# Two attention layers that score all head pairs twice: sums gathered by half batch, maxima split on VectorE, reciprocals later, visits placed anew

### What does this kernel compute?

```python
# L0, per batch: x [256, 512], context [256, 512], 16 heads of 16
q, k, v = conv1x1(Wq, x), conv1x1(Wk, ctx), conv1x1(Wv, ctx)   # each [16, 16, 512]
attn = softmax(einsum('bhdi,bhdj->bhij', q, k) * 16 ** -0.5)   # [16, 512, 512] a batch
out = einsum('bhij,bhdj->bhdi', attn, v).reshape(B, 256, 512)
return conv1x1(Wo, out) + bo[None, :, None] + x
# L2, per batch, with biases on q, k, v and a mask on the keys
attn  = softmax(where(kv_mask, (q * 0.25) @ k, -inf))
mean, ex2 = attn @ v, attn @ (v * v)
std = sqrt(relu(ex2 - mean * mean))
return (masked_instance_norm(x, mask) * std + mean) * mask
```

### What was edited?

- Third layer: the softmax sums go to DRAM by half batch, right behind the half's rows, each half with its own semaphore `gathered[half]`; before, one DMA for the whole batch was issued after the last half.
- The `hi` part of the maxima is copied by VectorE (before: ScalarE), which then subtracts for the `lo` part. VectorE handles its pieces at the slot of their visit (before: one unit later).
- VectorE takes the reciprocals at unit 11 (before 7). In the third layer `clip`, the square roots and `normalize` move from units 19, 21, 23 to 21, 24, 26.
- GpSimd splits `q1` and `k1` ahead of `join` and the moments; SyncE issues the reciprocals after `k0`'s parts.
- `VISITS` are placed anew in both layers.

```diff
     if l2:
-        VISITS = {1: "O O", 4: "q0", 7: "O O O O", 10: "k0", 13: "O", 15: "q1", 18: "O m1", 19: "O O", 22: "O O", 25: "O O", 28: "k1",
-                  31: "O O", 34: "O O", 37: "O O", 40: "O", 42: "m0 O", 45: "v0", 48: "v1a O O", 51: "O O", 54: "O O", 56: "v1b",
-                  59: "O O", 62: "O O"}
+        VISITS = {0: "O", 3: "O", 5: "q0a", 7: "q0b", 10: "O O O O m1", 13: "k0", 15: "O O", 18: "O O", 21: "O",
+                  23: "q1", 26: "k1", 29: "O O O", 32: "v0", 33: "O O", 36: "O O", 39: "O O", 42: "O O", 44: "m0 O",
+                  46: "v1", 48: "O", 51: "O O", 54: "O O", 57: "O O", 60: "O", 62: "O"}
     else:
-        VISITS = {2: "O", 4: "q0a", 7: "q0b", 10: "O", 12: "m1 O", 15: "k0a", 17: "k0b", 20: "O O", 23: "q1a", 25: "q1b", 28: "O O",
-                  31: "k1", 34: "m0 O O", 37: "v0a", 39: "v0b", 42: "O O", 45: "v1a", 47: "O", 50: "v1b", 52: "O", 55: "y0",
-                  58: "O O", 61: "y1", 63: "O"}
+        VISITS = {2: "O", 3: "q0", 6: "k0", 9: "q1", 12: "O m1", 14: "O", 16: "k1a", 19: "O", 22: "O", 24: "k1b",
+                  27: "v0", 30: "O O", 33: "O", 35: "v1a", 38: "v1b", 40: "O", 43: "m0 O", 46: "y0", 49: "O", 51: "O",
+                  54: "O", 56: "O", 59: "y1", 61: "O", 63: "O"}
...
                     if l2:
+                        ge(sp, compact_in, 16 * b)
                         for s in range(2):
                             sp.dma_start(o_scr[:, 4 * half:4 * half + 4, s, :], oT[64 * s:64 * s + 32, 4 * half:4 * half + 4, :]).then_inc(o_out[half], 16)
+                        sp.dma_start(sum_scr[8 * half:8 * half + 8].rearrange("(r s) n -> s r n", s=2), oT[32:P:64, 4 * half:4 * half + 4, :]).then_inc(gathered[half], 16)
...
-                        sp.dma_start(sum_scr.rearrange("(r s) n -> s r n", s=2), oT[32:P:64, :, :]).then_inc(gathered, 16)
-                        sp.wait_ge(gathered, 16 * (b + 1))
+                        for half in range(2):
+                            sp.wait_ge(gathered[half], 16 * (b + 1))
...
                 part("q0", n + 2)
-                if l2:
-                    part("k0", n + 2)
-                    reciprocals(n - 1)
-                    maxima_out(n, 1)
-                else:
-                    maxima_out(n, 1)
-                    reciprocals(n - 1)
+                maxima_out(n, 1)
                 load_x(n + 3)
                 maxima_in(n, 1)
-                if not l2:
-                    part("k0", n + 2)
+                part("k0", n + 2)
+                reciprocals(n - 1)
...
                 act.wait_ge(filled, no + 1)
-                if what[0] == "m":
-                    ge(act, max_written[i], 32 * m)
-                    act.activation(max_hi[:, i, :], G[0:32, 0:P], ACT.Copy).then_inc(mhi_put[i], 1)
-                elif what[0] in "qk":
+                if what[0] in "qk":
...
                 if b and g % (OG // 2) == 0:
                     act.wait_ge(o_out[g // (OG // 2)], 32 * b)
-                    if l2 and g == 0:
-                        act.wait_ge(gathered, 16 * b)
+                    if l2:
+                        act.wait_ge(gathered[g // (OG // 2)], 16 * b)
...
                 if what[0] == "m":
+                    dve.wait_ge(filled, no + 1)
+                    ge(dve, max_written[i], 32 * m)
+                    dve.tensor_copy(max_hi[:, i, :], G[0:32, 0:P]).then_inc(mhi_put[i], 1)
                     dve.wait_ge(mhi_put[i], m + 1)
...
                     for at, what, m in pieces_of(n):
-                        if at // 2 == u - 1 and on_dve(what):
+                        if at == v and on_dve(what):
                             piece(what, m)
...
-                    if exists(n - 1) and u == 7:
+                    if exists(n - 1) and u == 11:
                         dve.wait_ge(compact_in, 16 * n)
...
                 split("k0", n + 2)
+                split("q1", n + 2)
+                split("k1", n + 2)
                 if exists(b):
                     join(b)
...
-                split("q1", n + 2)
-                split("k1", n + 2)
```

More of the change, by code:

```diff
@@ L893, in pair_layer @@
         scored2, expd, weighed, o_moved = (sem(n) for n in ("scored2", "expd", "weighed", "o_moved"))
-        o_out = [sem(f"o_out{i}") for i in range(2)]
-        gathered, compact_in, inverted, rec_out, rinv_in, att_in, normed = (
-            sem(n) for n in ("gathered", "compact_in", "inverted", "rec_out", "rinv_in", "att_in", "normed"))
+        o_out, gathered = ([sem(f"{n}{i}") for i in range(2)] for n in ("o_out", "gathered"))
+        compact_in, inverted, rec_out, rinv_in, att_in, normed = (
+            sem(n) for n in ("compact_in", "inverted", "rec_out", "rinv_in", "att_in", "normed"))
         res_in, y_raw, y_put, stored = (sem(n) for n in ("res_in", "y_raw", "y_put", "stored"))
@@ L1295, in _ @@
                             unload(m, part // (WEIGHS // OG))
-                        if at == v and what != "O" and part == of - 1 and not (l2 and what[0] == "v"):
+                        if at == v and what[0] != "m" and what != "O" and part == of - 1 and not (l2 and what[0] == "v"):
                             piece(what, m)
@@ L1305, in _ @@
                             act.activation(sq[:, t, :], x_res[:, t, :], ACT.Square, accum_out=small[:, 1, t:t + 1]).then_inc(squares, 1)
-                    if l2 and exists(n - 1) and u == 21:
+                    if l2 and exists(n - 1) and u == 24:
                         act.wait_ge(clipped, n)
@@ L1372, in _ @@
             for n in range(-1, BATCHES + 1):
-                for u in range(UNITS):
-                    if exists(n + 1):
+                for v in range(2 * UNITS):
+                    u = v // 2
+                    if v % 2 == 0 and exists(n + 1):
                         dve.wait_ge(scored1, UNITS * (n + 1) + u + 1)
@@ L1379, in _ @@
                     for at, what, m in pieces_of(n):
-                        if at // 2 == u - 1 and on_dve(what):
+                        if at == v and on_dve(what):
                             piece(what, m)
-                    if exists(n - 1) and u == 7:
+                    if v % 2 == 0:
+                        continue
+                    if exists(n - 1) and u == 11:
                         dve.wait_ge(compact_in, 16 * n)
@@ L1389, in _ @@
                             variance(n - 1)
-                        if u == 19:
+                        if u == 21:
                             clip(n - 1)
-                        if u == 23:
+                        if u == 26:
                             normalize(n - 1)
```

### What does the profiler show before the change?

The page is one execution under the profiler, slowest core; times in us unless marked ns, Lnnn a source line. Parts: engine busy times, 40 slices in busy tenths (PEclk is TensorE's granted clock), DMA queues, the critical chain, the costliest instruction groups (busy, mean ns, idle before and its releaser), DMA issues. The chain is left out here.

```text
span 4336.1 us, 57443 instructions
## 1 busy us (share of the span) xinstructions
PE 3847.6 (89%) x19776; PEld 2685.9 (62%) x19776; DVE 2236.8 (52%) x4724; ACT 1606.3 (37%) x3017; POOL 789.4 (18%) x441
## 2 busy tenths in 40 slices
PE   7999769999899997969999899997969988848996
PEld 2333248888688886858888688886823333235663
DVE  5666355555555555345555555555355666322331
ACT  2666632232323233132233323233126565613342
POOL 2121121111211112121111211112122232220000
PEclk7999879999899998979999899998979999969998
DMA  6676221110101101031110201101065655246663
GB/s 180 174 187 167 90 86 44 44 44 5 64 22 44 44 5 61 19 101 44 44 44 5 64 22 44 44 5 61 19 191 142 163 156 145 67 146 149 158 158 94
DMA packets 258936, 362.82 MB, mean 84 GB/s; under 512 B 29200, under 2 KB 139184, under 8 KB 258240
## 3 DMA queue, kind: packets, MB, share of 16 engines
q1 hardware_dynamic: 239200, 341.96, 28.2%
q10 hardware_dynamic: 19584, 18.88, 1.3%
HBM read 255.59 MB, written 105.17 MB: 83 GB/s over the span
## 5 line engine op out<-in xcount | busy, mean ns | idle before, releaser
L1377 DVE TENSOR_REDUCE l_nmax<-l_R 128x2 f32<-128x1024 f32 x512 | 608.5, 1221 | 370.9 <-PE l_R L1171 370.3
L1884 ACT ACTIVATE l_probs<-l_S,l_nmax 128x257 f32<-128x257 f32 x512 | 244.0, 477 | 1066.4 <-DVE l_nmax L1991 1066.4
L1292 ACT ACTIVATE l_pT<-l_R 128x1024 f32<-128x1024 f32 x512 | 508.2, 1024 | 223.0 <-PE l_R L1182 218.5
L1991 DVE TENSOR_REDUCE l_nmax<-l_S 128x1 f32<-128x257 f32 x512 | 214.4, 419 | 244.7 <-PE l_S L1814 241.7
L1814 PE MATMUL l_S<-l_k,l_q 128*128 128x257 f32 x1024 | 305.9, 380 | 3.7 <-DVE l_q L1973 3.7
L1476 PE MATMUL l_G<-l_wv_hi,l_ctx_hi 128*128 128x256 f32 x1024 | 300.6, 294 | 0.0
L1171 PE MATMUL l_R<-l_ks,l_qs 48*128 48x512 f32 (+1 forms) x1024 | 240.4, 476 | 64.2 <-ACT l_pT L1292 33.4
L1477 PE MATMUL l_G<-l_wv_lo,l_ctx_hi 128*128 128x256 f32 x1024 | 284.1, 277 | 0.0
L1478 PE MATMUL l_G<-l_wv_hi,l_ctx_lo 128*128 128x256 f32 x1024 | 283.9, 277 | 0.0
L1832 PE MATMUL l_V<-l_pT,l_v 128*128 128x256 f32 x1024 | 265.0, 381 | 3.3 <-DVE l_pT L2005 3.3
L1930 POOL TENSOR_TENSOR l_wq_lo<-l_raw_wq,l_wq_hi 128x1024 fp32r<-128x1024 f32 x32 | 76.4, 2388 | 1046.3 <-ACT l_wq_hi L1870 1046.3
(11 more groups left out here) (208 smaller groups left out, 8264.9 us busy)
## 6 DMA issues: line engine op xcount, KB each, us to landing
l_parts<-l_hi SPq DMA_DIRECT2D x128, 256.0 KB, 4.0
l_qs<-l_parts SPq DMA_DIRECT2D x64, 384.0 KB
l_ks<-l_parts SPq DMA_DIRECT2D x64, 384.0 KB
l_parts<-l_lo SPq DMA_DIRECT2D x64, 256.0 KB, 5.8
l_o_rows<-l_oT SPq DMA_DIRECT2D x64, 256.0 KB, 8.6
l_raw_wk<-in_L_xattn_wk_dram SPq DMA_DIRECT2D x32, 512.0 KB
l_raw_wv<-in_L_xattn_wv_dram SPq DMA_DIRECT2D x32, 512.0 KB, 6.9
l_raw_wq<-in_L_xattn_wq_dram SPq DMA_DIRECT2D x32, 512.0 KB
```

The lines of the kernel that those rows point to most:

```text
L1292: act.activation(pT[:, k % NP, :, :], ring[ring_at["E", n, u] % RING][:, :, :], ACT.Exp, scale=SCALE).then_inc(expd, 1)
L1377: dve.tensor_reduce(nmax[:, hp // 4, hp % 4, :, qt], ring[ring_at["S", n + 1, u] % RING][:, :, :], AX.X, ALU.max, negate=True)\
L1884: act.activation(probs[:, s % 4, :], S[s % 2][:, 0:KEYS], ACT.Exp, bias=nmax[:, s % 4:s % 4 + 1], accum_out=rsum[:, s % 4:s % 4 + 1]).then ...
L1991: dve.tensor_reduce(nmax[:, s % 4:s % 4 + 1], S[s % 2][:, 0:KEYS], AX.X, ALU.max, negate=True).then_inc(maxed, 1)
```

### How fast was the old version?

| | value |
|---|---|
| median of 3 runs | 4347.68 us (4335.28 to 4351.23) |
| profiled execution | 4337.9 us, span 4336.1 us |
| TensorE matmul busy, whole span | 3847.6 us, 89% |
| VectorE busy | 2236.8 us, 52% |
| ScalarE busy | 1606.3 us, 37% |
| GpSimd busy | 789.4 us, 18% |
| mean granted TensorE clock | 0.935 |

### What happened to the run time?

Faster: a run takes 1.5% less time than it did.

The changed kernel takes 4280.75 us, the median of 4 runs (4269.32 to 4289.01), against 4344.66 us for the kernel before, measured beside it (4 runs, 4335.28 to 4351.23). The ratio is 0.9853, with a 95% interval of 0.982 to 0.9885. The forecast was 4310 us with a range of 4282 to 4336, so the time lies 1.25 us under the range.

A forecast was written before the change was run, and what follows sets the result against it. TensorE was taken to set the pace in both layers, so only its idle time could be won: 28 (third layer) + 14 (first) - 4 (new waits) = 38 us off 4348, so 4310 us, between 4282 and 4336.

The forecast's parts named there:

- the price of the first layer: First layer: later reciprocals and one engine for the maxima win 3.4 us a batch, 27 us in 8, 14 counted.
- two waits: First layer: TensorE waits 7.3 us for VectorE, held in four reciprocals, and 5.1 us for the maxima to leave G.
- The halving: First layer: of 27 us expected in 8 batches, the forecast counted only 14 us.
- the change can only win back idle time: Both layers: almost no TensorE work is removed, so only its idle time, 5 to 7 us in 70, can be won.
- 4 us lost in new waits: New places: the rest should be even, with 4 us lost as VectorE now waits for its pieces at their slot.
- The third layer: 28 us forecast: Third layer: earlier half sums and later weighings remove TensorE's 5.2 us a batch; 36 us in 7 batches, 28 counted.
- The wait of ScalarE for the DMA of the sums: Third layer: ScalarE's first unload waits 21.6 us in three waits; exps queue behind and TensorE waits 15.6 us.
- way to the other side: Third layer: moments end after clip's new slot, costing 5 us in each of 8 batches; 4360 us; chance of slower 0.06.

### Why was the prediction wrong?

**The direction was right and the waits were named rightly; the sum was short.** 38 us were forecast off 4348; 63.9 us came (4344.66 to 4280.75), and 62.6 us in the spans of the two traces. By layers the forecast was 32.7 us short on the first and 16.7 us over on the third. That the total came as near as it did is luck, as the two errors partly cancel.

**The step that failed is the price of the first layer: 14 us forecast, 46.7 us measured in the traces.** The forecast named two waits: VectorE stands in the reciprocal of the softmax sums until their DMA has landed, and TensorE waits for VectorE; and TensorE waits for the maxima to leave the PSUM tile `G`. It priced them at 3.4 us a batch from the idle time charged to TensorE, 27 us in all, and counted half. The main cause of the measured gain is the reciprocals' place, at unit 11 and not 7. In a kernel with all of the change but the first layer's new visits, putting them back to unit 7 in that layer alone made five middle batches 26.4 us longer (285.7 against 259.3 us); the layer's end went from 498.8 to 534.9 us, of which 2.3 us lie ahead of the first reduction. The price was too small by three things:

- The halving. The forecast counted 14 of 27 us without a reason for this layer. No other wait took the place of those removed: VectorE was busy 197 us and ScalarE 192 us in the 262.7 us of the middle batches, and TensorE had 0.7 us of idle time left, where it had 22.4 us before.
- A wait left out. The maxima held TensorE up twice a batch, 6.4 us at each of two pieces in five batches, and the forecast had one of the two. With the 8.8 us for VectorE the waits come to 4.3 us a batch, 35 us in 8 batches.
- The clock. The forecast said that the change can only win back idle time. But the same matmuls ran faster too: 4.5 us of the 26.2 us that the middle batches gained are shorter busy time, with the granted clock at 0.98 before and 1.00 after. With the reciprocals alone put back it was more: 15.1 us of idle time and 11.3 us of slower matmuls, the clock falling from 1.00 to 0.96. Right behind a wait of 3.94 us, sixteen weighings took 3.58 us; 8 us later sixteen took 1.92 us. Such a wait of TensorE cost its own length and then the slower matmuls behind it. The Trainium skill, in "TensorE: Matmul & The Clock Gate", Part 1, says that "the default state is throttled, and activity releases the throttle"; the traces of the middle batches agree, with 1.00 where TensorE had 0.7 us of idle time in 262.7 us, and 0.96 where it had 15.1 in 285.7. One stretch does not fit: from 36 to 56 us of the kernel before TensorE was busy 19.5 of 20 us, and the granted clock was 0.51.

Not all of the 46.7 us is so explained. The middle batches make 26.2 us, the batch ahead of them 3.2 and the stretch behind them 10.0; 0.7 us lie ahead of the first reduction and 6.6 us in the stretch at low clock.

**The new visits and the maxima were not what gained in the first layer.** The forecast had the new places as even, with 4 us lost in new waits. With the old places back the layer ended at 498.8 us, 4.7 us sooner. With the maxima on two engines again it ended at 507.4 us, 3.9 us later. Three kernels with the changed first layer ended it at 502.2 to 505.0 us, so neither is far outside the spread. The waits don't add up: with the reciprocals already back at unit 7, putting the maxima back too left the middle batches at 284.9 us against 285.7.

**The third layer: 28 us forecast, 11.3 us measured.** The wait of ScalarE for the DMA of the sums, 21.6 us in three batches, did go, and the first half of a batch fell from between 38.5 and 40.7 us to 32.1 us. Not all of it was this wait's. The forecast had charged to it all 15.6 us in which TensorE waited for ScalarE's exps in three batches; by halves of the batches 10.9 us of these, in three waits, stand in the first halves, where the sums are waited for, and 4.6 us in the second. And the second half grew from between 32.3 and 34.6 us to between 37.2 and 43.0 us. The forecast had this as its way to the other side (a chain of reciprocals, two DMA hops, join and moments that ends after `clip`'s slot) and gave it little weight. It happened, at 13.2 us of VectorE's time in five batches, and took back most of the gain but not all. SyncE issues the reciprocals 28 us into a batch (20.5 to 22.3 us before). `clip` was moved by two units, but as the first half had become shorter its turn came 43.9 to 44.0 us into a batch, where it had run at 45.1 to 47.3 us. With `clip`, the roots and `normalize` three units later still, the third layer took 642.5 us, 27.2 us less than before the change, which is about the 28 us forecast. And with the sums gathered whole again, ScalarE waited 37.6 us in six batches and the layer took 653.3 us, no longer than with the half gather: with `clip` where the change has it, the half gather gains nothing that can be told from the spread between kernels with the same third layer (650.5 to 663.4 us).

**What stays open.** 6.6 us of the first layer come from a stretch of some 20 us at its start at half clock, in the kernel before and one other but not in six more; why is not settled. Had the changed kernel had such a stretch too, its time would lie inside the forecast range, which it left by 1.25 us. With the old visits, unit 7 and the maxima on two engines all put back in the first layer, its last add began at 542.0 us, 8.2 us before that of the kernel before; these may be the order of GpSimd and SyncE, or chance. The untouched second layer was 4.3 us shorter, and it spreads by 9.8 us over eight traces. In the second halves of the third layer TensorE's wait for the exps grew from 1.4 to 1.6 us a batch to 3.5 to 3.6 us, and with `clip` later it was still 3.0 us in two batches; its cause was not looked for.

### What carries over to other kernels?

Where TensorE is the pace of a stretch, price a wait of it at its own length plus the slower matmuls behind it: here 26.4 us came back from 15.1 us of idle time in one comparison (seven waits in five batches, up to 3.9 us long), and 26.2 us from 21.7 us in the other (three waits a batch, the longest 2.2 us). Before moving a consumer's step, such as `clip`, count in microseconds the whole chain that feeds it and the time at which its turn comes: here the chain began 6 to 7 us later, the slot was two units later, and the turn still came sooner, because the batch had become shorter ahead of it. And of an edit made of many parts, put back one at a time: here one number, 11 for 7, carried most of the gain in its layer.

### What did the hardware show that was not expected?

- In these traces the granted clock followed the length of TensorE's waits more than their sum. With no wait over 0.2 us in five batches the clock was 1.00. With seven waits of up to 3.9 us for VectorE (15.1 us of idle time in all) it was 0.96. With waits of 1.3 us at the two pieces behind the maxima and 1.6 us on average for VectorE (the longest 2.6), and more idle time in all (20.8 us), it was 0.99.
- The broadcast load of `rinv` took 5.2 to 5.3 us from issue to its first use with little behind it, and 6.0 to 9.8 us with 256 KB writes and the stacking of the next batch issued right behind it. With those held back it was 7.2 us in the batch that had shown 9.8.
- A wait is put down to the last link: TensorE's 5.5 us "for the maxima" in the third layer were VectorE's 5.5 us in `clip`, which stands ahead of the maxima in its order.
